# One table of stage times and the place of the blank rows, in a gated-delta layer with a mixture of experts

## The chip, the core and the metric

The kernel runs on one core of a Trainium2 chip. The metric is the device time of one execution in microseconds (us). A core has five engines with a queue of instructions each: TensorE (PE, with its weight loads shown as PEld), VectorE (DVE), ScalarE (ACT), GpSimd (POOL) and SyncE (SP), which here only starts DMA transfers. Engines wait for each other through semaphores alone: an instruction that waits holds everything behind it on its engine.

## The reference, cut to what matters

T = 2048 tokens of width 256, everything in fp32. Two sublayers, each on a layer norm of its input and added to it.

```
# 1: gated delta rule, 16 value heads (8 key heads), head width 64
qkv = silu(causal_conv4(x @ W_qkv.T));  z = x @ W_z.T
beta = sigmoid(x @ W_b.T);  g = -exp(A_log) * softplus(x @ W_a.T + dt_bias)
q, k = l2norm(q) / 8, l2norm(k)
for each token:  S = S * exp(g);  S += k (v - k S) * beta;  o = q S
y = rmsnorm(o) * norm_weight * silu(z);  out = y @ W_out.T
# 2: experts
h = rmsnorm(x) * norm_w;  scores = softmax(h @ router_w.T)
4 of 32 experts per token, weights normalized to 1
out = x + sum_4 w * (silu(h W1g) * (h W1u)) W2  +  the same with one shared expert of width 256
```

## The kernel before

**Chunks, blocks, pairs.** The recurrence is computed in 32 chunks of 64 tokens. Two chunks are a block of 128 tokens (16 blocks), two blocks a pair (8 pairs). The two halves of the 128 partitions hold two groups of heads. For a pair p the stages are, by name:

- proj, mul, tap, silu: projection on PE (L1428), and the convolution of four taps as one multiply on ACT (L932) and three multiply-adds on DVE (L1146), in eight parts of two tiles. ss (L1438) sums the squares of q and k on PE, ssq (L1153, L1156) moves the sums, rpow takes the power -0.5 on POOL (L773).
- kt, kn, kb, ke: keys turned to token rows (L1450), scaled, and turned back (L1461). kk (L1472) forms the products of keys with keys and queries.
- dload, nd, scan: the decay matrix of each chunk. dload brings rows of a table (SP, L649), nd is one product on POOL (L794), scan a running product on DVE (L1172). nt (L1183, L1184) multiplies kk by it.
- lg, lx, el, xt: the inverse of the lower triangle. el is 31 steps of two instructions (L807, L810) on POOL, each step waiting for the one before; for the first and last pair it is on DVE. xt (L1209, L1210) transposes its result.
- ta, pm, pe, tm, tc: two 32 x 32 quarters are merged into 64 x 64: pm (L1482) and tm (L1492) on PE, the copies on ACT (ta L974 and L977, pe L967, tc L984).

For each chunk n: v, ks, qs, u, ku, au on PE (L1503, L1511, L1521, L1531, L1541, L1550), with r, ue, oe on ACT, up, su on DVE, sd (L832) and kqs (L823) on POOL. These are the recurrence: each chunk needs the state of the one before. u needs tc of its pair.

For each block b: osq, nin, npow (POOL, L773), yn, yt (L1573), yg and op (L1580) give the layer's output, with z and zs (L1563, L1012) from the same pair. x2, lnp, xn, rmp, hh normalize it (lnp and rmp are powers on POOL). ht, htb, rt (L1588, L1023, L1595) give the router's logits, mx, ex, tk, rank, slot find each token's four experts and its row in each expert's list. send (POOL, L851) scatters the block's rows to the tensor slotted in DRAM, four indirect DMAs.

**Slotted and its blank rows.** Each expert owns STRIDE = 2176 rows of slotted. The expert phase reads whole tiles of 128 rows, so what follows an expert's last row must be a blank row (zeros and the number 1, which as a destination is out of use). Before, 17 DMAs of ACT (L923) write blank rows over a whole stretch of every expert's area, one at each block, ahead of the sends of that block; ACT waits for the landing of the previous one before it issues the next.

**The end.** "lists" works out from the counts which 95 tiles there are (DVE), "rows" and "table" bring their addresses to one row. SP waits for the table, for all sends and all blank rows, and then loads the tiles of rows (L708, xrow). PE runs 16 shared-expert tiles (L1644, L1665, L1676), of which the last four come behind the lists, and then the 95 tiles (L1631, L1653, L1665, L1678). Transposing tile 0 stands ahead of the last shared tile. Last, the four rows of each token are added.

**What sets the order.** There is no scheduler at run time. The tables STEADY, END_0 and END_1 give each stage of a pair a planned time in us, relative to the pair's start, which is PAIR = 93.38 us after the one before. schedule() sorts all stages of all pairs by time, and every engine's program is that one list, each engine taking the stages it has a part in. A time thus only decides who stands ahead of whom. PE's four working banks of PSUM are handed out in turn in that same order: each stage waits until the stage that held its bank has been read out.

## Time and profile before

| | |
|---|---|
| runs | 1122.57, 1125.41, 1113.13 us; median 1122.57 |
| profiled execution | 1120.57 us, its span 1118.8 us |
| mean granted TensorE clock | 0.875 of full speed |
| busy: PE, DVE, ACT, POOL | 960.8, 670.0, 490.4, 622.5 us |
| DMA | 165.32 MB, of which blank rows 17 x 4128 KB |
| HBM | 65.76 MB read, 101.55 MB written |
| chain that ended last | PE 51%, POOL 17%, DVE 12%, issue 8% |

The page follows one execution. Busy shares are a mean over stages with different limits; the timelines (start, duration, engine, line, operation, tiles, and in square brackets the idle time before with what ended it) show who waited. The granted clock is the share of full speed that TensorE was given. Between 105 and 745 us the same pattern comes back with each pair; from 869 us on the shared experts run, from 945 us the expert tiles.

### The profile page before, as it was taken

How to read it: one execution, taken by the hardware profiler on the slowest of the kernel's cores; microseconds unless marked ns; L12 is line 12 of the kernel's file. 1: busy time of each engine (PE TensorE's matmuls, PEld its weight loads, DVE VectorE, ACT ScalarE, POOL GpSimd, SP SyncE). 2: the span in 40 equal slices, each digit the busy share in tenths (PEclk: the TensorE clock that was granted, in tenths of full speed). 3: DMA queues.
4: the chain of work that ended last, by engine and by line, in shares of the span. 5: the costliest groups of instructions: out<-in, count | busy, mean ns of one | idle time of the engine just before them, and what ended most of it. 6: DMA issues, size and time to landing. Idle time of an engine off the chain costs nothing.

```text
span 1118.8 us, 31656 instructions
## 1 busy us (share of the span) xinstructions
PE 960.8 (86%) x12419; PEld 823.9 (74%) x12419; DVE 670.0 (60%) x1626; ACT 490.4 (44%) x938; POOL 622.5 (56%) x775
## 2 busy tenths in 40 slices
PE   4876899888998999889889989997488597999998
PEld 3764688787787878778877888786477255888887
DVE  6368948575765666486567657666924244444446
ACT  4533445354543545363444535352152322555552
POOL 3031148857875786688568748854404111565653
PEclk9788889789888978998887889889688798999999
DMA  6748027439466934966593581011133904445558
GB/s 243 211 94 208 1 59 196 141 75 269 128 181 147 267 108 115 236 170 176 133 282 89 128 215 40 24 45 30 39 152 129 360 26 137 129 148 149 155 181 296
DMA packets 181617, 165.32 MB, mean 148 GB/s; under 512 B 75219, under 2 KB 173916, under 8 KB 180576
## 3 DMA queue, kind: packets, MB, share of 16 engines
q10 hardware_dynamic: 70768, 72.65, 24.4%
...
HBM read 65.76 MB, written 101.55 MB: 150 GB/s over the span
## 4 chain that ended last, share of the span: by engine, by line
PE 51%; POOL 17%; DVE 12%; issue 8%; ACT 2%; DMA 2%; SPq 0%; DVEq 0%; POOLq 0%; ACTq 0%
PE ps L1653 7%; POOL arena L810 6%; PE ps L1563 5%; POOL arena L807 5%; DVE arena L1146 4%; PE ps L1678 4%; POOL nrm L773 4%; PE ps L1428 3%; PE ps L1580 3%; PE ps L1482 3%; PE ps L1492 3%; PE ps L1472 3%; PE ps L1461 2%; PE ps L1644 2%; PE ps L1438 2%
## 5 line engine op out<-in xcount | busy, mean ns | idle before, releaser
L1146 DVE SCALAR_TENSOR_TENSOR arena<-ps,cw,arena 128x256 f32<-128x256 f32 x384 | 155.3, 473 | 51.3 <-ACT arena L932 51.3
L1428 PE MATMUL ps<-work,arena 128*128 128x259 f32 x512 | 159.3, 467 | 16.1 <-DVE arena L1146 10.6
L1428 PEld LDWEIGHTS ps<-work,arena 128*128 128x128 f32 x512 | 115.4, 234 | 42.8 <-DVE arena L1146 12.1
L862 POOL DMA_INDIRECT picked<-work x95 | 94.3, 993 | 77.9 <-issue 57.1
L851 POOL DMA_INDIRECT slotted<-hr,slots x64 | 63.5, 993 | 101.4 <-DVE slots L1297 85.3
L810 POOL TENSOR_TENSOR arena<-arena 128x31 f32<-128x31 f32 (+15 forms) x186 | 109.9, 591 | 14.6
L1335 DVE TENSOR_TENSOR work<-work,ps 128x128 f32<-128x128 f32 (+1 forms) x111 | 34.0, 306 | 125.8 <-ACT work L1043 123.9
L807 POOL TENSOR_TENSOR arena<-arena 128x31 f32<-128x31 f32 (+15 forms) x186 | 95.0, 511 | 12.4
L1653 PE MATMUL ps<-arena,work 128*128 x380 | 97.8, 380 | 0.0
L932 ACT ACTIVATE arena<-ps,cw 128x256 f32<-128x256 f32 x128 | 58.0, 471 | 88.0 <-PE ps L1428 56.1
L832 POOL TENSOR_TENSOR work<-work,ec 128x512 f32<-128x512 f32 x32 | 33.9, 1058 | 89.2 <-PE ps L1521 71.2
L1043 ACT ACTIVATE work<-ps 128x128 f32<-128x128 f32 (+1 forms) x111 | 32.5, 292 | 100.3 <-PE ps L1644 54.0
L1653 PEld LDWEIGHTS ps<-arena,work 128*128 128x128 f32 x380 | 64.9, 190 | 4.9
L943 ACT ACTIVATE arena<-arena 128x512 f32<-128x512 f32 x64 | 40.2, 628 | 58.1 <-DVE arena L1146 57.8
L1563 PE MATMUL ps<-work 128*128 128x256 f32 x256 | 63.2, 404 | 0.0
L1580 PE MATMUL ps<-work 128*128 128x256 f32 x256 | 60.6, 391 | 1.2 <-DVE work L1240 1.2
L1563 PEld LDWEIGHTS ps<-work 128*128 128x128 f32 x256 | 53.3, 209 | 9.3
L794 POOL TENSOR_TENSOR work<-work,nbeta 128x512 f32<-128x512 f32 x32 | 40.6, 1271 | 35.1 <-DVE arena L1172 35.1
L773 POOL TENSOR_TENSOR nrm<-nrm,mhalf 128x16 f32<-128x16 f32 x16 | 49.9, 3117 | 17.9 <-DVE nrm L1227 17.8
L1678 PE MATMUL ps<-arena,work 128*128 x190 | 56.8, 382 | 0.0
L1580 PEld LDWEIGHTS ps<-work 128*128 128x128 f32 x256 | 50.1, 197 | 9.1 <-issue 1.6
L1037 ACT ACTIVATE work<-ps 128x256 f32<-128x256 f32 x95 | 36.5, 384 | 33.0 <-PE ps L1631 32.7
...
## 6 DMA issues: line engine op xcount, KB each, us to landing
slotted<-blank ACTq DMA_DIRECT2D x17, 4128.0 KB, 19.6
...
```

The lines of the kernel that those rows point to most:

```text
L773: g.tensor_tensor(out_, in_, mhalf[:, 0:in_.shape[1]], ALU.pow).then_inc(S[name], 1)
L807: g.tensor_tensor(t, nl[:, j + 1:H, j:j + 1].broadcast_to([P, rows, cols]), tl[:, j:j + 1, 0:cols].broadcast_to([P, rows, cols]), ALU.mult ...
L810: g.tensor_tensor(tl[:, j + 1:H, 0:cols], tl[:, j + 1:H, 0:cols], t, ALU.add).then_inc(S["el"], 1)
L851: g.indirect_dma_start(out=slotted, out_offset=bass.IndirectOffsetOnAxis(ap=slots[:, k:k + 1], axis=0), in_=hr[:, k, :], in_offset=None).t ...
L862: g.indirect_dma_start(out=picked, out_offset=bass.IndirectOffsetOnAxis(ap=to, axis=0), in_=yrow(j), in_offset=None, bounds_check=TOPK * T ...
L932: a.activation(ca[:, f % 2, i, :], from_[:, 0:W2], ACT.Copy, scale=cw[:, u, 0:1]).then_inc(S["mul_out"], 1)
L1146: v.scalar_tensor_tensor(out=acc_, in0=bank_of("proj", p, s_, i)[:, k:k + W2], scalar=cw[:, u, k:k + 1], in1=acc_, op0=ALU.mult, op1=ALU.a ...
L1428: ins = mm(to[:, 0:WX], wqkv[:, k, m:m + P], xt2[:, p % 3, k, :], start=k == 0, stop=k == KD - 1)
L1563: ins = mm(to[:, W2 * j:W2 * j + W2], wz[:, d, m:m + P], xt2[:, p % 3, d, TAPS - 1:TAPS - 1 + W2], start=d == 0, stop=d == KD - 1)
L1580: ins = mm(W3[:, 0:DIM], ygt[:, u, :], wo[:, u, :], start=u == 0, stop=u == UT - 1)
L1653: ins = mm(up_[:, 0:2 * I], ht[:, j % 2, k, :], arena[:, bass.ds(at_ + 2 * I * k, 2 * I)], start=k == 0, stop=k == KD - 1)
L1678: ins = mm(y, eat[:, n % 2, 0, :], arena[:, bass.ds(weights_at.pop(j) + 2 * KD * I, DIM)], start=True, stop=True)
```

## The change

Three things are changed; what is computed is the same.

1. The times in the three tables, and so the order. dload of chunk 0 is issued a pair ahead. The sends of a block, the state's decay sd and the powers lnp and rmp stand elsewhere on POOL. npow of the second block stands five steps of el sooner. z, pm and kt change places on PE. Two of the four scans move into the recurrence.
2. Sums of squares: 8 matmuls with 128 columns of weights and both columns of parind, where there were 32 of 64 columns with one. The result lies in another order, so ssq has four instructions.
3. The 17 writes of blank rows are gone. Behind the lists, 128 blank rows are written right behind each expert's last row: 4 by POOL as indirect DMAs, 12 by ACT and 16 by SP, whose addresses come from registers loaded from gap_first.

Two lines of the tables, and the rest of the code:

```diff
@@ -52,234 +53,231 @@
...
-    "dload": [(-48.4, 0), (-45.6, 1), (-41.7, 2), (-33.8, 3)],
...
+    "dload": [(-119.56, 0), (-41.66, 1), (-35.03, 2), (-34.38, 3)],
...
-    "send": [(199.1, 0), (235.3, 1)],
-    "blanks": [(199.2, 0), (235.3, 1)],
+    "send": [(212.28, 0), (235.3, 1)],
...
-BLANKS = {item: t for t, item in enumerate([item for item in SCHEDULE if item[0] in ("blank", "blanks")][:NB + 1])}
...
+        def fill_gaps(engine, kind, lo, hi):
+            for e in range(lo, hi, AHEAD):
+                n = min(AHEAD, hi - e)
+                rows_at = nc.values_load_multi_w_load_instructions(
+                    gap_first[0:1, e:e + n], engines=(kind,), min_val=0, max_val=E * STRIDE - P,
+                    skip_runtime_bounds_check_because="an expert has at most T rows of its STRIDE")[1]
+                for at_ in rows_at:
+                    engine.dma_start(slotted[bass.ds(at_, P), :], blank).then_inc(S["blank_sent"], 16)
...
+            sp.wait_ge(S["rows_out"], 1)
+            fill_gaps(sp, mybir.EngineType.SP, *GAPS["sp"])
             sp.wait_ge(S["table_out"], 1)
-            sp.wait_ge(S["sent"], 16 * TOPK * NB)
-            sp.wait_ge(S["blank_sent"], 16 * (NB + 2))
+            sp.wait_ge(S["sent"], 16 * (TOPK * NB + GAPS["pool"][1]))
+            sp.wait_ge(S["blank_sent"], 16 * (1 + E - GAPS["pool"][1]))
...
-                    pool.wait_ge(S["blank_sent"], 16 * (b + 2))
...
+                if name == "lists":
+                    pool.wait_ge(S["rows_out"], 1)
+                    for e in range(*GAPS["pool"]):
+                        g.indirect_dma_start(out=slotted, out_offset=bass.IndirectOffsetOnAxis(ap=gap_at[:, e:e + 1], axis=0),
+                                             in_=blank, in_offset=None).then_inc(S["sent"], 16)
...
-                if (name, *ix) in BLANKS:
-                    t = BLANKS[name, *ix]
-                    act.wait_ge(S["blank_sent"], 16 * (t + 1))
-                    act.dma_start(by_rank[t * P:(t + 1) * P, :, :],
-                                  blank.unsqueeze(1).broadcast_to([P, E, WIDE])).then_inc(S["blank_sent"], 16)
...
+                if name == "lists":
+                    act.wait_ge(S["rows_out"], 1)
+                    fill_gaps(act, mybir.EngineType.Activation, *GAPS["act"])
...
+                    for hp in range(2):
+                        for e in range(2):
+                            ins = v.tensor_scalar(to[half(hp), :, e, :], per[half(e), :, :, hp], EPS, factor, ALU.add, ALU.mult)
+                    ins.then_inc(S["ssq_out"], 1)
...
+                v.tensor_tensor(gap_first, total, expert_at, ALU.add)
+                done(v.scalar_tensor_tensor(out=hot[:, 0, :], in0=total, scalar=me, in1=expert_at, op0=ALU.add, op1=ALU.add))
+                v.tensor_copy(gap_at, hot[:, 0, :]).then_inc(S["rows_out"], 1)
...
-                    for c in range(4):
+                    for b in range(2):
                         for kt in range(KT):
-                            for hp in range(2):
-                                ins = mm(to[half(hp), KT * c + kt:KT * c + kt + 1], sq[:, kt, C * c:C * c + C],
-                                         parind[:, hp:hp + 1], start=True, stop=True)
+                            at_ = 2 * (KT * b + kt)
+                            ins = mm(to[:, at_:at_ + 2], sq[:, kt, P * b:P * b + P], parind, start=True, stop=True)
```

**Place 1: POOL, the end of the solve in pairs 1 to 6.** In the lists, L807 and L810 are the two halves of a step of el (L815 and L818 in the changed kernel). Before:

```order
L807 TENSOR_TENSOR arena<-arena 128x175
L810 TENSOR_TENSOR arena<-arena 128x7x25
L851 DMA slotted<-hr,slots 69760x258 x4
L807 TENSOR_TENSOR arena<-arena 128x156
L810 TENSOR_TENSOR arena<-arena 128x6x26
L807 TENSOR_TENSOR arena<-arena 128x135
L810 TENSOR_TENSOR arena<-arena 128x5x27
L807 TENSOR_TENSOR arena<-arena 128x112
L810 TENSOR_TENSOR arena<-arena 128x4x28
L807 TENSOR_TENSOR arena<-arena 128x87
L810 TENSOR_TENSOR arena<-arena 128x3x29
L832 TENSOR_TENSOR work<-work,ec 128x512
```

Now:

```order
L818 TENSOR_TENSOR arena<-arena 128x2x30
L815 TENSOR_TENSOR arena<-arena 128x31
L818 TENSOR_TENSOR arena<-arena 128x31
L781 TENSOR_TENSOR rn<-rin,mhalf 128x16
L781 TENSOR_TENSOR small<-small,mhalf 128x1
L858 DMA slotted<-hr,slots 69760x258 x4
L802 TENSOR_TENSOR work<-work,nbeta 128x512
L840 TENSOR_TENSOR work<-work,ec 128x512
L781 TENSOR_TENSOR small<-small,mhalf 128x1
L831 TENSOR_TENSOR work<-arena 128x512 x2
```

The sends (slotted<-hr,slots) stood between two steps, and the state's decay (work<-work,ec) between two later ones. Now both stand behind the last step, with rpow (rn), lnp (small) and an nd (nbeta) ahead of the decay, and rmp (small) behind it.

**Place 2: PE, from the last stages z and proj to tm, in a steady pair.** proj is L1428 (L1446), kt L1450 (L1467), pm L1482 (L1499), kb L1461 (L1478), ht L1588 (L1605), rt L1595 (L1612), tm L1492 (L1509). Before:

```order
L1563 MATMUL ps<-work 128x256 x8
L1428 MATMUL ps<-work,arena 128x259 x4
L1450 MATMUL ps<-ident,arena 64x64 x32
L1482 MATMUL ps<-arena 32x32 x64
L1461 MATMUL ps<-ident,work 64x64 x16
L1588 MATMUL ps<-ident,hr 128x128 x2
L1461 MATMUL ps<-ident,work 64x64 x16
L1595 MATMUL ps<-wr,htb 128x32 x2
L1492 MATMUL ps<-arena 32x32 x64
```

Now:

```order
L1580 MATMUL ps<-work 128x256 x8
L1446 MATMUL ps<-work,arena 128x259 x4
L1499 MATMUL ps<-arena 32x32 x64
L1467 MATMUL ps<-ident,arena 64x64 x32
L1478 MATMUL ps<-ident,work 64x64 x16
L1605 MATMUL ps<-ident,hr 128x128 x2
L1478 MATMUL ps<-ident,work 64x64 x16
L1612 MATMUL ps<-wr,htb 128x32 x2
L1509 MATMUL ps<-arena 32x32 x64
```

pm stands ahead of both kt, no longer behind them. ht and rt stay ahead of tm.

**Place 3: ACT, behind the last softmax of the router.** L1027 (L1034) is that exponential, L1043 (L1053) the silu of a shared-expert tile. Before:

```order
L1027 ACT_TABLE_LOAD
L1027 ACTIVATE rt,small<-rt,small 128x32
L1043 ACT_TABLE_LOAD
L1043 ACTIVATE work<-ps 128x256
L1049 ACTIVATE work<-ps 128x256
```

Now:

```order
L1034 ACT_TABLE_LOAD
L1034 ACTIVATE rt,small<-rt,small 128x32
L605 TENSOR_LOAD gap_first
L609 ISA
L609 DMA slotted<-blank 128x258
```

The pair of an ISA instruction (it sets the address) and a DMA comes eight times, then again a TENSOR_LOAD of registers and four more; only then comes the silu of the next shared tile. SP has the same two groups with eight pairs each.

## Rows read from the trace of the kernel before

**Rows 1.** The page, part 1: busy us, share of the span, instructions of each engine.

```profile
PE 960.8 (86%) x12419; PEld 823.9 (74%) x12419; DVE 670.0 (60%) x1626; ACT 490.4 (44%) x938; POOL 622.5 (56%) x775
```

**Rows 2.** Timeline of ACT: start us, us, engine, line, operation, tiles, count, [idle before].

```profile
150.01 2.40 ACT L984 ACTIVATE work<-ps 32x512 f32<-32x512 f32 x4 [2.48 <-PE ps L1492]
...
443.52 2.40 ACT L984 ACTIVATE work<-ps 32x512 f32<-32x512 f32 x4 [1.45 <-PE ps L1492]
...
474.52 0.84 ACT L932 ACTIVATE arena<-ps,cw 128x256 f32<-128x256 f32 x2 [6.55 <-DMA slotted<-blank]
...
643.75 2.40 ACT L984 ACTIVATE work<-ps 32x512 f32<-32x512 f32 x4 [1.91 <-PE ps L1492]
...
651.91 0.38 ACTq L923 DMA_DIRECT2D slotted<-blank  x1
...
743.65 2.40 ACT L984 ACTIVATE work<-ps 32x512 f32<-32x512 f32 x4 [1.53 <-PE ps L1492]
```

**Rows 3.** Timeline of POOL in one pair, 434 to 540 us.

```profile
497.70 2.91 POOL L773 TENSOR_TENSOR nrm<-nrm,mhalf 128x16 f32<-128x16 f32 x1
...
510.99 1.07 POOL L851 DMA_INDIRECT slotted<-hr,slots  x1 [0.24 <-issue]
...
515.88 0.47 POOL L807 TENSOR_TENSOR arena<-arena 128x156 f32<-128x156 f32 x1
...
519.68 1.04 POOL L832 TENSOR_TENSOR work<-work,ec 128x512 f32<-128x512 f32 x1
...
521.74 0.25 POOL L810 TENSOR_TENSOR arena<-arena 128x31 f32<-128x31 f32 x1
...
521.95 2.94 POOL L773 TENSOR_TENSOR rn<-rin,mhalf 128x16 f32<-128x16 f32 x1
...
524.88 1.03 POOL L794 TENSOR_TENSOR work<-work,nbeta 128x512 f32<-128x512 f32 x1
...
529.95 0.55 POOL L773 TENSOR_TENSOR small<-small,mhalf 128x1 f32<-128x1 f32 x1 [1.45 <-DVE small L1258]
```

**Rows 4.** Timeline of PE in the same pair.

```profile
462.04 1.20 PE L1511 MATMUL ps<-work 64*64 64x64 f32 x31 [2.08 <-issue]
...
491.84 2.03 PE L1438 MATMUL ps<-parind,arena 128*64 128x1 f32 x64
...
502.35 0.66 PE L1573 MATMUL ps<-ident,work 128*128 128x128 f32 x4 [2.22 <-DVE work L1233]
...
506.51 3.58 PE L1438 MATMUL ps<-parind,arena 128*64 128x1 f32 x64
...
529.34 3.69 PE L1482 MATMUL ps<-arena 32*32 32x32 f32 x123 [1.19 <-DVE arena L1146]
...
538.49 1.71 PE L1492 MATMUL ps<-arena 32*32 32x32 f32 x54
```

**Rows 5.** Busy us of each engine by stretch, then granted clock, DMA share, GB/s.

```profile
505.00:510.00 5.00, 4.94 (x71) 4.50 (x70) 4.56 (x13) 0.94 (x2) 4.43 (x8) 0.50 0.28 96
```

**Rows 6.** Groups by line, all of the span: busy us, mean ns, idle before.

```profile
L1438 PE MATMUL ps<-parind,arena 128*64 128x1 f32 x1024 | 42.2, 216 | 3.7 <-DVE arena L1146 3.7
...
L1573 PE MATMUL ps<-ident,work 128*128 128x128 f32 x128 | 23.5, 313 | 24.6 <-DVE work L1233 14.5 <-DVE work L1240 10.0
```

**Rows 7.** The end: timelines of DVE, PE, ACT and SP, 922 to 945 us.

```profile
928.94 0.17 DVE L1297 CAST slots<-slotf 128x4 uint32<-128x4 f32 x1
...
929.97 3.75 PE L1644 MATMUL ps<-arena,work 128*128 128x512 f32 x4 [2.04 <-DMA work<-base]
...
933.75 0.38 ACT L1043 ACTIVATE work<-ps 128x256 f32<-128x256 f32 x1 [8.46 <-PE ps L1644]
...
939.91 5.08 SPq L708 DMA_DIRECT2D work<-slotted  x9
...
942.09 0.44 PE L1631 MATMUL ps<-ident,work 128*128 128x128 f32 x2 [1.31 <-DMA work<-slotted]
```

**Rows 8.** The page, part 6: DMA issues, count, KB each, median us to landing.

```profile
slotted<-blank ACTq DMA_DIRECT2D x17, 4128.0 KB, 19.6
```

More of the change, by code:

```diff
@@ L63 @@
-    "scan": [(-29.1, 0), (33.5, 1), (34.8, 2), (36.6, 3)],
-    "tap": [(-25.7, 0), (-20.4, 1), (-17.6, 2), (-7.3, 3), (4, 4), (7.5, 5), (14, 6), (27.5, 7)],
-    "silu": [(-22.7, 0), (-17.4, 1), (-4.6, 2), (-3.3, 3), (7, 4), (10.6, 5), (17.1, 6), (37.8, 7)],
-    "ss": [(-6.7, 0), (8.5, 1)],
-    "ssq": [(-4.4, 0), (12.2, 1)],
-    "rpow": [(24.2, 0)],
+    "mul": [(-29.2, 0, 0), (-28.8, 0, 1), (-23.45, 1, 0), (-23.3, 1, 1), (-21.59, 2, 0), (-18.5, 2, 1), (-8.08, 3, 0), (-8, 3, 1),
+          (-2.58, 4, 0), (0.3, 4, 1), (1.3, 5, 0), (1.8, 5, 1), (12.8, 6, 0), (24.27, 6, 1), (25.48, 7, 0), (26.7, 7, 1)],
@@ L69 @@
+    "scan": [(-29.81, 0), (31.73, 1), (51.62, 2), (55.26, 3)],
+    "tap": [(-25.7, 0), (-20.4, 1), (-19.27, 2), (-7.18, 3), (1.39, 4), (3.64, 5), (14, 6), (27.5, 7)],
+    "silu": [(-24.9, 0), (-8.91, 1), (-4.08, 2), (-3.3, 3), (10.29, 4), (12.09, 5), (24.86, 6), (45, 7)],
+    "ss": [(-7.45, 0), (8.5, 1)],
+    "ssq": [(-3.41, 0), (6.81, 1)],
+    "rpow": [(24.31, 0)],
     "kt": [(27.3, 0), (28.5, 1)],
-    "kn": [(31.1, 0), (31.8, 1)],
+    "kn": [(31.1, 0), (34.3, 1)],
     "kb": [(34.2, 0), (35.9, 1)],
-    "ke": [(36.3, 0), (37.2, 1)],
@@ L127 @@
-    "blanks": [(199.2, 0), (235.3, 1)],
[8 rows of a table added]
+    "osq": [(150.6, 0), (177.16, 1)],
+    "nin": [(155.59, 0), (170.33, 1)],
+    "npow": [(154.61, 0), (177.68, 1)],
+    "yn": [(160.14, 0), (183.41, 1)],
+    "yt": [(162.8, 0, 0), (166.29, 0, 1), (185.87, 1, 0), (195.1, 1, 1)],
+    "yg": [(164.82, 0, 0), (166.56, 0, 1), (190.23, 1, 0), (191.91, 1, 1)],
+    "op": [(167.6, 0), (198.22, 1)],
+    "x2": [(167.83, 0), (199.22, 1)],
+    "xin": [(147.7, 0), (235.33, 1)],
+    "lnp": [(174.2, 0), (211.83, 1)],
@@ new lines @@
+    "xn": [(169.57, 0), (213.3, 1)],
+    "rmp": [(174.42, 0), (216.87, 1)],
+    "hh": [(179.56, 0), (219.52, 1)],
+    "base": [(156, 0), (184.04, 1)],
+    "hr": [(178.25, 0), (230.46, 1)],
+    "ht": [(176.54, 0), (222, 1)],
+    "htb": [(183.22, 0), (220.49, 1)],
+    "rt": [(181.26, 0), (223.7, 1)],
+    "mx": [(180.45, 0), (221.08, 1)],
+    "ex": [(187.66, 0), (230.92, 1)],
+    "tk": [(189.72, 0), (221.08, 1)],
+    "rank": [(195.44, 0), (228.28, 1)],
+    "slot": [(192.92, 0), (233.48, 1)],
@@ L138 @@
-    "scan": [(-29.1, 0), (33.5, 1), (34.8, 2), (36.6, 3)],
-    "tap": [(-25.7, 0), (-20.4, 1), (-17.6, 2), (-7.3, 3), (4, 4), (7.5, 5), (14, 6), (27.5, 7)],
-    "silu": [(-22.7, 0), (-17.4, 1), (-4.6, 2), (-3.3, 3), (7, 4), (10.6, 5), (17.1, 6), (37.8, 7)],
-    "ss": [(-6.7, 0), (8.5, 1)],
-    "ssq": [(-4.4, 0), (12.2, 1)],
-    "rpow": [(24.2, 0)],
+    "mul": [(-30.75, 0, 0), (-28.8, 0, 1), (-23.45, 1, 0), (-23.3, 1, 1), (-21.59, 2, 0), (-18.5, 2, 1), (-8.08, 3, 0), (-8, 3, 1),
+          (-2.58, 4, 0), (0.3, 4, 1), (1.3, 5, 0), (1.8, 5, 1), (12.8, 6, 0), (24.27, 6, 1), (25.48, 7, 0), (26.7, 7, 1)],
@@ L144 @@
+    "scan": [(-29.81, 0), (31.73, 1), (51.62, 2), (55.26, 3)],
+    "tap": [(-25.7, 0), (-20.4, 1), (-19.27, 2), (-7.18, 3), (1.39, 4), (3.64, 5), (14, 6), (27.5, 7)],
+    "silu": [(-25.17, 0), (-8.91, 1), (-4.08, 2), (-3.3, 3), (10.29, 4), (24.45, 5), (24.86, 6), (45, 7)],
+    "ss": [(-7.45, 0), (8.5, 1)],
+    "ssq": [(-3.41, 0), (6.81, 1)],
+    "rpow": [(24.31, 0)],
     "kt": [(27.3, 0), (28.5, 1)],
-    "kn": [(31.1, 0), (31.8, 1)],
+    "kn": [(31.1, 0), (34.3, 1)],
     "kb": [(34.2, 0), (35.9, 1)],
-    "ke": [(36.3, 0), (37.2, 1)],
@@ L213 @@
[L213 to L218 removed]
+    "mul": [(-29.2, 0, 0), (-28.8, 0, 1), (-23.45, 1, 0), (-23.3, 1, 1), (-21.59, 2, 0), (-18.5, 2, 1), (-8.08, 3, 0), (-8, 3, 1),
+          (-2.58, 4, 0), (0.3, 4, 1), (1.3, 5, 0), (8.93, 5, 1), (12.8, 6, 0), (24.27, 6, 1), (25.48, 7, 0), (26.7, 7, 1)],
@@ L219 @@
+    "scan": [(-29.48, 0), (31.73, 1), (51.62, 2), (55.26, 3)],
+    "tap": [(-25.7, 0), (-20.4, 1), (-19.27, 2), (-7.18, 3), (1.39, 4), (3.64, 5), (14, 6), (27.5, 7)],
+    "silu": [(-24.9, 0), (-8.91, 1), (-4.08, 2), (-3.3, 3), (4.41, 4), (12.09, 5), (24.86, 6), (45, 7)],
+    "ss": [(-11.2, 0), (8.5, 1)],
+    "ssq": [(-3.41, 0), (6.81, 1)],
+    "rpow": [(24.31, 0)],
     "kt": [(27.3, 0), (28.5, 1)],
-    "kn": [(31.1, 0), (31.8, 1)],
+    "kn": [(31.1, 0), (31.34, 1)],
     "kb": [(34.2, 0), (35.9, 1)],
-    "ke": [(36.3, 0), (37.2, 1)],
```

140 lines of the change are left out of this document (53 added, 87 removed), and 115 rows, old and new, of tables (END_0, END_1, STEADY).

## The prediction

> **What bounds the kernel now.** I read the page's busy shares first, then the ACT timeline for the rhythm of the pairs, then the POOL and PE timelines of one pair, then the last 40 us before the expert tiles.
>
> PE is busy for 86% of the span and POOL for 56% [rows 1]. No engine is full, so I look for the loop that returns to itself. Stage tc copies the merged triangular inverses of a pair of blocks, and its four copies at L984 mark each pair. The first is at 150.01, the seventh at 743.65 [rows 2]: 593.6 us for six periods, **98.9 us a period**. The loop runs from tc of one pair through two chunks of the recurrence, the last decay matrix (nt), the solve on POOL (31 steps "el", L807 and L810), the transpose xt on DVE, pm and tm on PE, to tc of the next.
>
> In the pair that begins at 443.52, the solve ends at 521.99 and the next tm (L1492) starts at 538.49 [rows 2 to 4]. Three things lie in that loop which the solve itself doesn't need:
> - the four sends of block 2p, from the end of the last step before them (510.75) to 515.88, 5.1 us, between steps 24 and 25 [rows 3];
> - the state decay sd, 1.0 us, between steps 28 and 29 [rows 3];
> - PE's order: pm (L1482) starts at 529.34 [rows 4], 7.4 us after the solve's end, since it stands behind the last projections and both kt, and takes banks that the last tap must free.
>
> PE in turn had lost time on the second block's output: npow of block 2p+1 runs at 497.70 behind step 18, and PE waits 2.22 us for what follows it [rows 3, 4]. After this stretch the granted clock reads 0.50, the 1.2 GHz level [rows 5], and the same 64 ss matmuls take 3.58 us at 506.51 against 2.03 us at 491.84 [rows 4].
>
> **The change, part by part.**
>
> 1. *Blank rows out of the pairs.* Seventeen writes of 4128 KB disappear. ACT did sit 6.55 us behind one of them at 474.52 [rows 2]. But the last one is issued at 651.91, and the period from 643.75 to 743.65, which has only its landing, takes 99.9 us [rows 2], no less than the mean of 98.9. So I cost their removal at **0**; the cover is the solve on POOL, which runs on while ACT and PE catch up. The stall of 2.08 us within the stream of PE at 462.04 [rows 4] is in the loop and falls under the blank traffic: 0 to 2.1 us a period if traffic causes it; I take 0 to 1 because nothing ties it to a transfer.
>
> 2. *Order within a pair.* Sends go behind the solve: −5.1. sd goes too: −1.0. One nd enters between steps 23 and 24: +1.0 (one takes 1.03) [rows 3]. kqs moves from before npow to behind step 0, inside the loop both times: 0. The matmuls ku now go ahead of au, about 1.0 us each: −1.0 at the first chunk. The solve thus ends 6.1 to 7.1 us sooner, at about 515.
>
>    Behind it POOL does rpow 2.9, lnp 0.55, the sends 5.1, nd 1.0, sd 1.0 and rmp 0.55, 11.1 us against 8.5 before (521.99 to 530.50) [rows 3]. rmp then ends at about 526. hh, ht, the second kb and rt stand before tm on PE. hh about 1.0 with its semaphores, ht 0.7, kb 2.0, rt 0.7: tm can start at about 530.4 instead of 538.49, **−8.1 us**.
>
>    PE has to keep up. pm no longer waits for the kt stages (2.1 us) and no longer for the banks of the last tap. With npow of the second block behind step 12 the wait of 2.22 us goes, as stage z also now stands there to fill. PE reaches pm by about 518 to 519 against 529.34, about when xt is done. The moved scans (1.2 us each on DVE) now lie between the recurrence's DVE steps, which had gaps of 1.4 to 1.8 us; I allow 1 us a period for their being in the way and for part 3. **Taken: −7 us a period**, bounds −3 (only the idle time and the ku turn) and −10 (all of −8.1, the stall, and 1 us by the clock). Six periods: **−42 us**.
>
> 3. *Sums of squares.* 64 records of PE become 16, each with 128 columns of weights. The old group takes 42.2 us for 1024 records, 2.6 us a stage; the nearest rows with a full 128x128 operand take 23.5 us for 128 records, 0.18 each [rows 6], so 16 cost 2.9 us. From the full-clock 2.03 to the half-clock 3.58 [rows 4] the old stage brackets that. Each evacuation on DVE becomes four instructions of about 0.16 us where there was one: +0.5 us, twice a pair. **0** in sum, bounds −1.7 to +0.5 a stage.
>    The Trainium skill (TensorE: Matmul & The Clock Gate, LDWEIGHTS) says that a load takes its columns divided by 1.2 GHz, whatever the rows. By it 64 loads of 64 columns are 3.4 us and 16 of 128 are 1.7, and the total would be some 20 us lower. The trace disagrees on the old form: 64 pairs in 2.03 us is 32 ns a pair, not 53.
>
> 4. *Opening and last pair.* Pair 0 has the new order of z, pm and kt but no output chain: −2 (0 to −5). In the last pair the solve is on DVE and its table changed little: −1 (0 to −3).
>
> 5. *Blank rows at the end: what is added.* The row counts are known just behind the last slots, 928.94 [rows 7], so rows_out comes at about 929.6 after three DVE instructions of 0.2. ACT then loads registers twice and issues 12 writes, SP 16. SP's later row loads are issued at 0.56 us each (5.08 for 9) [rows 7]; with two register loads, estimated at one issue each, ACT is held for 7.9 us, until about 937.5. Queued behind is the silu of shared tile 12, which ran at 933.75 [rows 7]: the remaining shared tiles, and with them the table, come 3.8 us later. The first row load was issued at 939.91; PE waited 1.31 us for it at 942.09 [rows 7], so there is **no slack left**: any delay of the blanks is exposed. 28 writes of 129 KB are 3.6 MB. The blank rows' own writes needed 19.6 us for 4128 KB [rows 8], so 17 us here: landed at about 947, first row at PE at about 950.5, +8.4. POOL's four go behind its last sends and end sooner. If instead only the issuing counts, the cost is +4; if the idle engine falls to 1.2 GHz, as where a first shared matmul group took 3.75 us at 929.97 [rows 7] against 1.9, add 2 to 3.5. **Taken: +9**, bounds +4 and +14.
>    The Trainium skill (DMA: Bandwidth & Descriptors, Anatomy of one DMA — SWDGE path) gives 2 us plus bytes over 436 GB/s. By it the same bytes land in about 10.5 us, the cost falls to some +4 and the total to 1080. No such rate shows on this kind of write here; the row decides.
>
> **Sum.** 0 − 42 + 0 − 2 − 1 + 9 = −36. The profiled execution took 1120.6 us (span 1118.8), 2 us under the median of three runs. It gives 1084.6; I say **1085 us**.
>
> **The rivals.**
> - *More than that, 1065 us (chance 0.12).* The second ss stage runs at full clock and is halved besides. For: 3.58 against 2.03 in one pair. 10 us a period, 60 + 3 − 8 = −55. The page's rule on loads would land here too. Against: pm, kb and kk run in a stretch of low clock whatever stands before them.
> - *PE only, 1109 us (0.20).* The solve ends sooner but PE doesn't reach pm in time, being 86% busy [rows 1]; 3 us a period: −18 − 3 + 9 = −12. For: pm already started 7.4 us behind the solve, so PE, not POOL, was the later one there.
> - *No gain in the pairs, 1130 us (0.07).* Each moved wait comes back elsewhere; only the end's +9 stays.
> - *Slower, 1146 us (0.06).* The sends now stand ahead of rmp on POOL, and tm stands behind ht and rt on PE. If the solve is not shortened by at least 2.6 us (11.1 − 8.5), rmp and with it tm come later than now: 2.7 us × 6 = 16, plus 9. It decides if nt of the last chunk or xt comes late, for example behind the moved scans.
>
> **How the numbers follow.** My forecast has 0.55, with −5 to −9 a period and the end's bounds: 1071 to 1098. The range takes that, the PE case and most of the high case: 1062 to 1114. The runs before spread over 1.1%, so 1% (1111 to 1134) is about what can be told. Faster by more: 0.55 + 0.12 + 0.12 of the PE case = 0.79. Within: 0.08 of the PE case and most of the case without gain, 0.14. Slower: 0.07.
>
> **What would show it.** The L984 marks should be about 92 us apart (about 89 right, 96 if PE binds), also in the period that had no blank write. The sends should stand behind the last step, the four starting 3.5 us after it. pm should begin within 1 us of xt's end. At the end, PE should wait 5 to 8 us for the first row load, with ACT issuing for 7 to 8 us before it. Prediction fails if the marks stay 98 apart, or if PE's wait for rows is above 15 us.

## The result: slower by 4.8%

The changed kernel takes 1172.99 us (median of 10 runs, 1164.39 to 1177.71) against 1120.56 us of the kernel before on the same chip: ratio 1.0475, 95% interval 1.043 to 1.0521. I had forecast 1085 us, and my range ended at 1114. In the trace the loss lies in the pairs first: the line that marks them (tc, now L991) comes 103 us apart in the pair that [rows 2 to 4] show, where I expected 92. ACT's timeline, columns as in [rows 2]:

```profile
464.43 2.41 ACT L991 ACTIVATE work<-ps 32x512 f32<-32x512 f32 x4 [1.52 <-PE ps L1509]
...
567.70 2.40 ACT L991 ACTIVATE work<-ps 32x512 f32<-32x512 f32 x4 [2.15 <-PE ps L1509]
```

The marks divide the 52.6 us by which the span grew (1118.8 to 1171.4). The opening takes 5.4 us more (155.38 for 150.01). The six periods take 24.0 more (617.6 for 593.6). The last pair takes 8.8 more (92.0 for 83.2); the way from its tc to the last slots takes 102.1 us in both. From the last slots to the first expert tile on TensorE it is 12.8 more (26.0 for 13.2), and behind that 1.6.

Page part 1 of the changed kernel, which answers to [rows 1]:

```profile
PE 973.7 (83%) x11651; PEld 826.0 (71%) x11651; DVE 722.8 (62%) x1677; ACT 494.1 (42%) x940; POOL 622.5 (53%) x779
```

PE and POOL do nearly the same work in a longer span. DVE, which got 51 more small instructions, is busy 52.8 us longer. That is the figure to be suspicious of. The small instructions behind the new sums of squares account for 7.7 us of it (10.4 for 2.7), and 24.2 us lie in one group of part 5 (busy, mean ns), the scans, which took 45.5 us in all before:

```profile
L1187 DVE TENSOR_TENSOR_SCAN arena<-arena,work 128x512 f32<-128x512 f32 x32 | 69.7, 2184 | 0.9 <-POOL work L802 0.9
```

The timelines of POOL, DVE and PE at the last chunk's scan, which the change put between up (L1229) and su (L1234) of the recurrence:

```profile
478.31 1.06 POOL L840 TENSOR_TENSOR work<-work,ec 128x512 f32<-128x512 f32 x1
479.30 2.50 POOL L831 TENSOR_TENSOR work<-arena 128x512 f32<-128x512 f32 x2
481.76 1.03 POOL L802 TENSOR_TENSOR work<-work,nbeta 128x512 f32<-128x512 f32 x1
...
477.05 0.69 DVE L1229 TENSOR_TENSOR work<-ps,ndb 128x512 f32<-128x512 f32 x1 [0.39 <-PE ps L1548]
477.66 6.23 DVE L1187 TENSOR_TENSOR_SCAN arena<-arena,work 128x512 f32<-128x512 f32 x1
483.81 0.66 DVE L1234 TENSOR_TENSOR work<-work,ps 128x512 f32<-128x512 f32 x1
...
484.61 1.56 PE L1528 MATMUL ps<-work 64*64 64x64 f32 x32 [3.27 <-DVE work L1234]
```

The scan takes 6.23 us and ends 1.1 us after POOL's string sd, kqs, kqs, nd has ended (482.79), so about its own length after it. By the records the scan began before the string (477.66 for 478.31, under the last send) and still ended behind all of it. The state's update waits behind it, and PE 3.27 us for that. It is 6.2 us in five pairs, 5.24 in one. Two further stalls of PE are new, each in front of work that was ready:

```profile
513.33 0.69 PE L1605 MATMUL ps<-ident,hr 128*128 128x128 f32 x2 [3.00 <-DVE hr L1279]
515.85 3.58 PE L1456 MATMUL ps<-parind,arena 128*128 128x2 f32 x16
...
532.51 0.70 PE L1590 MATMUL ps<-ident,work 128*128 128x128 f32 x4 [3.87 <-DVE work L1255]
...
552.50 3.83 PE L1499 MATMUL ps<-arena 32*32 32x32 f32 x128 [0.27 <-ACT work L1019]
...
563.85 1.36 PE L1509 MATMUL ps<-arena 32*32 32x32 f32 x42
```

The first is the transpose ht, now ahead of the value transposes and the sums of squares. The second is yt, which waits for a gated half that stands behind the top-k stage tk on DVE. pm comes 88.1 us behind tc, 85.8 before. The solve's last step ended at 539.97, 75.5 us behind tc, against 78.5 before [rows 2, 3]: it did gain 3 us, and nothing came of it.

The first stall costs more than its 3 us. Windows around it (busy us of PE, PEld, DVE, ACT, POOL, then granted clock, DMA share, GB/s):

```profile
505.00:513.00 8.00, 5.33 (x51) 4.14 (x49) 5.34 (x13) 2.81 (x4) 6.52 (x11) 0.97 0.39 92
513.00:516.00 3.00, 2.67 (x19) 2.01 (x19) 1.65 (x5) 2.09 (x4) 3.00 (x1) 0.50 0.46 114
516.00:520.00 4.00, 4.00 (x28) 3.98 (x30) 1.43 (x4) 0.47 (x1) 3.61 (x7) 0.50 0.00 0
520.00:525.00 5.00, 5.00 (x70) 4.73 (x67) 1.32 (x8) 2.03 (x5) 4.45 (x8) 0.73 0.33 83
```

Behind the idle time the granted clock is 0.50, the 1.2 GHz level, for 7 us and more (513 to 520), and the sums of squares take 3.58 us in it; the pair's second ones, at 536.39, take 1.84.

The end, on DVE, ACT, SP and PE, answers to [rows 7]:

```profile
967.09 0.17 DVE L1312 CAST slots<-slotf 128x4 uint32<-128x4 f32 x1
...
968.69 11.13 ACTq L609 DMA_DIRECT2D slotted<-blank  x12
...
968.71 13.82 SPq L609 DMA_DIRECT2D slotted<-blank  x16
...
982.14 0.69 PE L1682 MATMUL ps<-ident,work 128*128 128x128 f32 x2 [8.81 <-DVE work L1353]
...
990.98 0.91 SPq L716 DMA_DIRECT2D work<-slotted  x2
...
993.07 0.44 PE L1648 MATMUL ps<-ident,work 128*128 128x128 f32 x2 [4.49 <-DMA work<-slotted]
```

SP issues its 16 gap writes in 13.82 us, 0.86 each, and the first row load follows 8.45 us later, when the last write has landed. ACT is held for 11.13 us; the shared blocks stand behind it and PE idles 8.81.

### The profile page after: what moved, and what is told of

Same layout as the page of the kernel before. It is cut to its first block, busy times and chain, and to the rows that moved or that the text cites. A ratio compares the mean times of both kernels' runs of the same rounds, so it can differ in the third digit from the quotient of the medians.

```text
span 1171.4 us, 30252 instructions
## 1 busy us (share of the span) xinstructions
PE 973.7 (83%) x11651; PEld 826.0 (71%) x11651; DVE 722.8 (62%) x1677; ACT 494.1 (42%) x940; POOL 622.5 (53%) x779
## 4 chain that ended last, share of the span: by engine, by line
PE 58%; DVE 20%; issue 11%; ACT 3%; POOL 3%; DMA 2%; SPq 1%; DVEq 0%; ACTq 0%; POOLq 0%
PE ps L1670 7%; PE ps L1446 5%; PE ps L1580 4%; PE ps L1597 4%; DVE arena L1156 4%; DVE arena L1187 4%; PE ps L1695 4%; PE ps L1528 3%; PE ps L1538 3%; PE ps L1456 3%; PE ps L1548 3%; PE ps L1509 3%; PE ps L1661 2%; PE ps L1489 2%; PE ps L1558 2%
## 5 line engine op out<-in xcount | busy, mean ns | idle before, releaser
L1156 DVE SCALAR_TENSOR_TENSOR arena<-ps,cw,arena 128x256 f32<-128x256 f32 x384 | 155.8, 474 | 30.0 <-ACT arena L939 29.8
L1446 PE MATMUL ps<-work,arena 128*128 128x259 f32 x512 | 145.8, 424 | 18.2 <-DVE arena L1156 12.4
L858 POOL DMA_INDIRECT slotted<-hr,slots x64 | 68.8, 1076 | 127.3 <-DVE slots L1312 111.3
L1446 PEld LDWEIGHTS ps<-work,arena 128*128 128x128 f32 x512 | 100.8, 209 | 39.1 <-DVE arena L1156 14.1
L818 POOL TENSOR_TENSOR arena<-arena 128x31 f32<-128x31 f32 (+15 forms) x186 | 108.0, 581 | 14.6
L939 ACT ACTIVATE arena<-ps,cw 128x256 f32<-128x256 f32 x128 | 57.1, 469 | 117.2 <-PE ps L1446 83.2
L815 POOL TENSOR_TENSOR arena<-arena 128x31 f32<-128x31 f32 (+15 forms) x186 | 96.6, 520 | 12.9 <-DVE arena L1205 0.7
L1670 PE MATMUL ps<-arena,work 128*128 x380 | 97.8, 380 | 0.0
L1580 PE MATMUL ps<-work 128*128 128x256 f32 x256 | 75.8, 450 | 8.6 <-DVE arena L1156 8.5
L1580 PEld LDWEIGHTS ps<-work 128*128 128x128 f32 x256 | 57.2, 229 | 21.8 <-DVE arena L1156 11.5
L1053 ACT ACTIVATE work<-ps 128x128 f32<-128x128 f32 (+1 forms) x111 | 32.5, 293 | 91.6 <-PE ps L1670 46.1
L1187 DVE TENSOR_TENSOR_SCAN arena<-arena,work 128x512 f32<-128x512 f32 x32 | 69.7, 2184 | 0.9 <-POOL work L802 0.9
L1528 PE MATMUL ps<-work 64*64 64x64 f32 x1024 | 45.2, 251 | 21.1 <-DVE work L1234 21.0
L1597 PE MATMUL ps<-work 128*128 128x256 f32 x256 | 60.2, 389 | 1.8 <-DVE work L1255 1.8
L1528 PEld LDWEIGHTS ps<-work 64*64 64x64 f32 x1024 | 41.6, 164 | 25.4 <-issue 24.9
L781 POOL TENSOR_TENSOR rn<-rin,mhalf 128x16 f32<-128x16 f32 x8 | 23.6, 2948 | 66.5 <-DVE rin L1171 66.5
```

The lines of the kernel that those rows point to most:

```text
L781: g.tensor_tensor(out_, in_, mhalf[:, 0:in_.shape[1]], ALU.pow).then_inc(S[name], 1)
L815: g.tensor_tensor(t, nl[:, j + 1:H, j:j + 1].broadcast_to([P, rows, cols]), tl[:, j:j + 1, 0:cols].broadcast_to([P, rows, cols]), ALU.mult ...
L818: g.tensor_tensor(tl[:, j + 1:H, 0:cols], tl[:, j + 1:H, 0:cols], t, ALU.add).then_inc(S["el"], 1)
L858: g.indirect_dma_start(out=slotted, out_offset=bass.IndirectOffsetOnAxis(ap=slots[:, k:k + 1], axis=0), in_=hr[:, k, :], in_offset=None).t ...
L1156: v.scalar_tensor_tensor(out=acc_, in0=bank_of("proj", p, s_, i)[:, k:k + W2], scalar=cw[:, u, k:k + 1], in1=acc_, op0=ALU.mult, op1=ALU.a ...
L1187: v.tensor_tensor_scan(d, d, nd[:, c % 2, :], 0.0, ALU.mult, ALU.add).then_inc(S["scan_out"], 1)
```

## The experiments

The kernel before took between 1114.1 and 1119.2 us beside the various runs, so the ratio to it is compared, with the mean period from first to seventh mark in the profile (before 98.9, changed 102.9). The moves are edits of numbers in the stage tables.

| kernel | us | ratio, interval | period |
|---|---|---|---|
| changed | 1172.99 | 1.0475 (1.043–1.0521) | 102.9 |
| order_only | 1180.69 | 1.0634 (1.0556–1.0711) | 107.5 |
| order_before | 1116.48 | 1.0037 (1.0004–1.007) | 95.2 |
| ss_only | 1119.75 | 1.0005 (0.9968–1.0042) | 98.4 |
| blanks_end | 1118.68 | 0.9986 (0.9958–1.0015) | 95.5 |
| blanks_spread | 1109.05 | 0.9943 (0.9903–0.9984) | 97.1 |
| scan_sooner | 1149.69 | 1.0359 (1.028–1.0438) | 99.4 |
| pool_parted | 1190.25 | 1.0733 (1.0649–1.0816) | 106.2 |
| pe_order | 1151.38 | 1.0247 (1.0181–1.0312) | 99.1 |
| scan_and_pe | 1127.36 | 1.0073 (1.0032–1.0114) | 95.2 |
| scan_and_ht | 1124.61 | 1.0072 (1.0038–1.0106) | 96.4 |
| scan_and_tk | 1138.30 | 1.0235 (1.0173–1.0297) | 98.1 |
| scan_moved | 1119.59 | 1.0058 (1.0028–1.0088) | 96.2 |
| gaps_off_act | 1126.98 | 1.0117 (1.0052–1.0183) | 95.5 |
| gaps_hidden | 1121.96 | 1.0079 (1.0044–1.0114) | 95.5 |
| order_hidden | 1106.59 | 0.9917 (0.989–0.9945) | 95.5 |
| send_late | 1106.56 | 0.9927 (0.9899–0.9955) | 95.3 |

**Which part of the change costs.** First the order against all the rest.

```diff
 # order_before: the changed kernel with the tables of the kernel before
-STEADY, END_0, END_1   (new order)
+STEADY, END_0, END_1   (order before, without "blank" and "blanks")
```

> The changed kernel with all three stage tables of the kernel before (less the blank rows' stages): what is left of the change is the sum of squares in 8 matmuls, its four small DVE operations, the blank rows at the end and none in the pairs. Theory A (the order costs the periods 24 us, the last pair 9, the opening 5, and the end pays 13 for the gap rows): the periods are back at 98 to 99 us, the end stays at 24 to 26 us from the slots to the first tile; 1121 + 13 = about 1134, 1130 to 1138. Rival (the new sum of squares or the missing blank writes cost the pairs, not the order): 1155 or more.

The order costs nearly all of it: with the order before, the rest of the change stands at 1.0037. By the periods the new order costs 7.7 us a pair (102.9 for 95.2). Its periods of 95.2 us were no part of my expectation; something in that rest gains 3.7 us a pair. The end is 13.8 us longer from the slots to the span's end (203.7 for 189.9).

```diff
 # order_only: the kernel before with the changed tables, blank stages kept
-STEADY, END_0, END_1   (order before)
+STEADY, END_0, END_1   (new order, "blank" and "blanks" at their old times)
```

> The kernel before with the changed kernel's stage tables; its blank writes stay in the pairs, at the times they had, and its old sum of squares and its end stay. Theory A (the order is what costs): periods of 102 to 104 us, the last pair and the opening longer as in the changed kernel; 1121 + 38 = 1155 to 1162. Rival (the order alone gains, as I forecast, and its loss comes only together with the new sum of squares or the end): 1080 to 1095.

It is slower even than the whole change and than the 1155 to 1162 that I expected; the rival is dead. In its periods the blank writes cost 4.6 us (107.5 for 102.9), in the old order 3.7 (98.9 for 95.2), by one profile each; whether the new order bears them worse isn't shown.

```diff
 # ss_only: the kernel before with
-for c in range(4): ... mm(to[half(hp), ...], sq[:, kt, C*c:C*c+C], parind[:, hp:hp+1])
+for b in range(2): ... mm(to[:, at_:at_+2], sq[:, kt, P*b:P*b+P], parind)
 # blanks_end: the kernel before without BLANKS, with GAPS and fill_gaps
```

> The kernel before with only the new sum of squares (8 matmuls of two columns in place of 32 pieces, four small DVE operations in place of one); its order, its blank writes and its end stay. The kernel with the order before and all the rest of the change had periods of 95.6 us where the kernel before has 98.9, 3.3 us less: this run and the next say which of the two parts that is. If the blank writes were what cost it: this run is within 3 us of the kernel before, periods 98 to 99. If the sum of squares was: periods near 95.6 and 15 to 20 us less than before, since the end is unchanged.

> The kernel before with only its blank rows moved: none in the pairs, the gap rows at the end; its order and its old sum of squares stay. If the blank writes cost the pairs 3.3 us each: periods of 95.6 to 96 us, an end 13 to 18 us longer, so within 5 us of the kernel before. If the sum of squares was what gained: periods of 98 to 99 and a time 12 to 18 us above before.

The sums of squares are worth nothing that the runs can tell, as forecast. The blank writes are worth 3.4 us a period, and the end takes that back. Where they cost is partly seen in the waits of PE (line waited for, releaser: us in total, times, longest) that have no releaser. Of blanks_end these are all:

```profile
PE ps L1383 <- issue: 3.5, 1, 3.5
PE ps L1531 <- issue: 3.2, 1, 3.2
PE ps L1541 <- issue: 2.5, 1, 2.5
```

Together 9.2 us, and none of it in the six periods (25, 757 and 810 us). The kernel before has 22.7 us of them, 12.2 in the six periods, beside 24.1 us in which ACT waits for the last blank write.

```diff
 # blanks_spread: the kernel before with
-    "blank": [(-30.4,)],
+    "blank": [(-14.0,)],
```

> The kernel before with one of its three blank writes of a pair issued 16 us later in the pair, so that each write has landed (19.6 us) before the next is asked for on ACT; before, ACT stood at 6 to 7 us for the one before in four places (24.1 us in all), and TensorE had 21.7 us of stalls with no releaser, of which 9.2 us are left without the pairs' blank writes. If ACT's hold is what the blank writes cost the pairs (3.3 us each): the periods fall to 96 to 97 us and the time by 10 to 18 us. If their traffic is (TensorE stalls that no wait explains): the periods stay at 98 to 99 and the time within 4 us of before.

In between. ACT's waits for blanks are gone, the period falls by 1.8 us to 97.1, and PE's stalls without a releaser stay (23.1 us, 13.9 in the six periods). So about half of the 3.4 us was ACT held, and half stays as long as the bytes are moved; the stalls go and come with the writes, but by what way a write stalls PE isn't shown. The gain is 6 us, not 10 to 18.

**The long scan.**

```diff
 # scan_sooner: the changed kernel, all tables
-    "scan": [..., (51.62, 2), (55.26, 3)],
+    "scan": [..., (51.62, 2), (51.7, 3)],
```

> The changed kernel with one stage moved in its tables: the scan of a pair's last chunk stands two DVE stages sooner (right behind the scan of chunk 2, ahead of that chunk's decay product, where GpSimd is not in its string of four full-width products). Nothing else is changed. Theory A (DVE is kept out by GpSimd's string, so the scan of 1.2 us takes 6.23 us, and the recurrence and TensorE wait for it): the scan falls to 1.2 to 1.9 us, each of the six periods loses 3 to 5 us, the median falls by 20 to 30 us, to 1143 to 1153. Theory B (the periods are set by TensorE's own order, its half clock and its waits, and the long scan lies beside them): within 5 us of 1173, though the scan is short. Theory C (a scan is long wherever it stands in the recurrence): it stays at 5 to 6 us in its new place, and the time at 1173.

No scan is over 1.98 us now, POOL's string is unchanged, and the period falls by 3.5 us. Theories B and C fall. The scan now runs ahead of the whole string, so it wasn't waiting for a result of it. The time lies where theory A had it, but the kernel before ran faster beside it (1114.1 us): by the ratio the gain is 1.2%, some 13 us, and not 20 to 30.

```diff
 # pool_parted: the changed kernel, first seven pairs
-    "kqs": [..., (149.26, 3)],
+    "kqs": [..., (154.0, 3)],
```

> The changed kernel with one GpSimd stage moved in its tables: the two products of queries and keys of the last chunk come behind the state decay that follows them, so that GpSimd's string beside the long scan is two products (about 2 us) and not four (4.5 us); the scan stays where it is. Theory A (GpSimd's unbroken string keeps the scan out until it ends): the scan falls from 6.23 us to 3 to 4 us, each period by 2 to 3 us if the products are not missed where they were, the median by 10 to 18 us. Theory B (TensorE's order sets the period): within 5 us of 1173. Theory C (the scan is long for its own place, by whatever DVE did before it): the scan stays at 6.23 us.

The scan follows POOL's string, untouched itself: with the string cut to sd and nd (488.47 to 490.52) it takes 3.78 us and again ends 1.1 us behind it. But the kernel gets slower. The two products, now behind the next decay, run straight ahead of npow on POOL, which comes late, and PE waits 3.63 us for a state update at 504.25. It shows what holds the scan, and is no repair; of the 10 to 18 us that I expected nothing came.

```diff
 # scan_moved: order_before, all tables
-    "scan": [(-29.1, 0), (33.5, 1), (34.8, 2), (36.6, 3)],
+    "scan": [(-29.1, 0), (33.5, 1), (49.7, 2), (55.26, 3)],
```

> The kernel order_before (the order of before, all else of the change; periods of 95.6 us, 1116.5) with only the scans of the last two chunks moved into the recurrence, the last one between the state product and the state's update, as in the changed kernel. Theory A (a full-width scan on DVE stands until GpSimd's string of products ends, wherever that meets): the last scan takes 4 to 6 us, and since TensorE waits for the update behind it, each of six periods grows by 2.5 to 4 us: 1131 to 1142. Rival (the long scan was a feature of the new order's other moves): it takes 1.2 to 2.3 us and the time stays within 5 us of 1116.

This is the fault put into the sound order, and it shows in part of the pairs only. POOL and DVE at the same place of two of its pairs:

```profile
449.66 1.05 POOL L837 TENSOR_TENSOR work<-work,ec 128x512 f32<-128x512 f32 x1
450.66 2.48 POOL L828 TENSOR_TENSOR work<-arena 128x512 f32<-128x512 f32 x2
453.11 1.03 POOL L799 TENSOR_TENSOR work<-work,nbeta 128x512 f32<-128x512 f32 x1
...
450.28 4.95 DVE L1184 TENSOR_TENSOR_SCAN arena<-arena,work 128x512 f32<-128x512 f32 x1
...
548.77 1.04 POOL L837 TENSOR_TENSOR work<-work,ec 128x512 f32<-128x512 f32 x1 [0.47 <-issue]
549.77 3.42 POOL L828 TENSOR_TENSOR work<-arena 128x512 f32<-128x512 f32 x2
...
550.20 1.91 DVE L1184 TENSOR_TENSOR_SCAN arena<-arena,work 128x512 f32<-128x512 f32 x1
```

Where the scan starts during sd it takes 4.95 us and that period is 98.3 us. Where it starts 0.4 us into the products, it takes 1.91 and POOL's products 3.42 instead of 2.48: POOL waits this time, and that period is 95.6. Two of seven scans are long, and the time (1.0058) can't be told from order_before's (1.0037), where I expected 15 us or more: the expectation was wrong in how many, and the rival in that there are none. A long scan costs a period about 2.7 us; whether it is long goes with when it arrives within the string. Why DVE gets in between in the one case and not in the other isn't settled.

The Trainium skill (SBUF — State Buffer, "SBUF: two separate sides") says that a DVE operation with two SBUF inputs and a GpSimd operation that reads SBUF take one port pair as an exclusive lock, for the whole instruction. That each waits in turn agrees with the two cases above. A wait over four of GpSimd's instructions goes beyond one instruction's lock.

**The stalls in PE's order.**

```diff
 # pe_order: the changed kernel, STEADY;  scan_and_pe: with scan_sooner's edit too
-    "ht": [(176.54, 0), ...],
+    "ht": [(180.0, 0), ...],
-    "tk": [(189.72, 0), ...],
+    "tk": [(192.0, 0), ...],
 # scan_and_ht, scan_and_tk: scan_sooner's edit and one of these two
```

> The changed kernel with two entries of its table for the first six pairs moved: the transpose of the first block's FFN input (it waits 3.0 us on TensorE, with ready matmuls behind it) behind the value transposes, the sum of squares and the query products, and the first block's top-k behind the second block's gated halves on DVE (TensorE waits 3.87 us for one of these). The long scan stays. Theory A (scan and TensorE's stalls add up): the two waits go, 4 to 6 us in each of five or six periods, the median at 1140 to 1152. Theory D (the six microseconds are slack: the solve on GpSimd and what follows it set the period's end): within 6 us of 1173.

> The changed kernel with the scan of the last chunk two DVE stages sooner and TensorE's two stalls taken away (both edits above). Theory A: the gains add up, from 1149.7 of the scan alone down to 1120 to 1130, periods of 93 to 95 us, which is under the 95.6 us of the order before: then the new order had only these two faults. Theory D: within 6 us of 1150.

> The kernel scan_sooner (1149.7) with only the transpose of the first block's FFN input moved behind ready matmuls on TensorE. It waited 3.0 us in each pair. If each stall costs its length: 3 us by 6 pairs, 1130 to 1136. If the top-k's stall carries it: 1146 to 1150.

> The kernel scan_sooner (1149.7) with only the first block's top-k moved behind the second block's gated halves on DVE. TensorE waited 3.3 us in each pair for one of these. If each stall costs its length: 1129 to 1136; if the transpose's stall carries it: 1146 to 1150. With both edits 1127.4 was measured, 22 us less.

Theory A holds for the sum: the scan gives 1.2% and the two stalls 2.3% by themselves, both 4.0%, of the 4.4% between the changed kernel and order_before. The single stalls don't add up: on top of the scan, ht alone gives 2.9%, tk alone 1.2% (its interval overlaps that of scan_sooner), both 2.9%. By the ratios ht is worth some 5 us a pair, more than the 3.0 it waited; by the profiles it is worth 3.0 (99.4 to 96.4), but the profiled execution of scan_and_ht was the longest of its ten. Ready work now fills its place. Windows of scan_and_ht there, columns as above:

```profile
484.00:488.00 4.00, 3.91 (x36) 3.24 (x35) 3.31 (x7) 2.36 (x4) 3.08 (x5) 1.00 0.75 180
488.00:492.00 4.00, 4.00 (x61) 3.54 (x62) 2.65 (x7) 3.00 (x6) 3.92 (x4) 0.57 0.32 82
492.00:496.00 4.00, 3.65 (x32) 2.91 (x29) 3.17 (x10) 2.17 (x5) 3.69 (x5) 1.00 0.36 99
```

The sums of squares (486.57) run at the full clock and take 1.92 us where they took 3.58 in scan_sooner. The clock falls here too, but later and for about 4 us, where it was 8 and more in the changed kernel. How much of the 2.9% is the clock and how much the wait, no run separates. With ht moved, tk's stall costs nothing that the runs can tell.

My expectation of 93 to 95 us for the periods is met in the first five but for one (93.4 to 95.6, on the mean 94.4, against 95.1 in order_before). The sixth takes 98.9, so over all six the repaired new order is as good as the old one (95.2), not better. Of the span, 3.5 us are gained in the first five periods and 8.9 lost in the opening, the last two pairs and the end; ht and tk were moved in the first six pairs' table alone.

**What the sends are worth.**

```diff
 # send_late: order_hidden (below), STEADY
-    "sd": [(115, 0), ...],        "send": [(199.1, 0), ...],
+    "sd": [(123.37, 0), ...],     "send": [(212.28, 0), ...],
```

> The kernel order_hidden (1106.6) with only the first block's sends and the next pair's first state decay moved behind the solve on GpSimd, in the first six pairs. My forecast's step (5.1 us of sends and 1.0 of decay leave the solve's path, and the path sets the period): periods of 90 to 91 us, 1075 to 1082. Rival (TensorE is busy 88.8 of 95.6 us in a period, with 0.7 to 1.4 us waits only: it is the bound, and the solve has slack to its row exchange): within 6 us of 1106, and TensorE's waits move from the solve's side to nowhere.

Nothing (0.9927 against 0.9917). POOL, DVE and PE of one pair of send_late, tc at 434.33, and then of order_hidden, tc at 436.98:

```profile
502.95 2.92 POOL L778 TENSOR_TENSOR rn<-rin,mhalf 128x16 f32<-128x16 f32 x1
508.11 0.42 DVE L1260 TENSOR_TENSOR row<-xin,ps 128x256 f32<-128x256 f32 x1 [4.62 <-PE ps L1594]
509.31 1.23 DVE L1221 STREAM_TRANSPOSE arena<-arena 128x1024 f32<-128x1024 f32 x1
516.48 3.75 PE L1496 MATMUL ps<-arena 32*32 32x32 f32 x125 [1.19 <-DVE arena L1153]
```

```profile
513.07 2.94 POOL L778 TENSOR_TENSOR rn<-rin,mhalf 128x16 f32<-128x16 f32 x1
513.14 1.25 DVE L1221 STREAM_TRANSPOSE arena<-arena 128x1024 f32<-128x1024 f32 x1
520.10 3.85 PE L1496 MATMUL ps<-arena 32*32 32x32 f32 x128 [1.20 <-DVE arena L1153]
```

The solve (it ends where L778 begins) is done 68.6 us behind tc instead of 76.1, 7.5 us sooner. But xt (L1221) stands on DVE behind x2 (L1260), which waits 4.62 us for PE's output projection, and pm (L1496) behind PE's own order and the last tap. pm starts 82.2 us behind tc for 83.1. Seven and a half microseconds became one.

**The end.**

```diff
 # gaps_off_act: scan_and_pe with the first edit; gaps_hidden: with both;
 # order_hidden: order_before with both
-GAPS = {'pool': (0, 4), 'act': (4, 16), 'sp': (16, 32)}
+GAPS = {'pool': (0, 12), 'act': (12, 12), 'sp': (12, 32)}
-SOON = max(NB - 4, 1)
+SOON = max(NB - 8, 1)
```

> The kernel scan_and_pe with the end's gap writes taken from ACT: 12 by GpSimd (1.26 us each), 20 by SP (0.86 us each). ACT's hold of 11 us goes, and with it TensorE's idle 8.5 us before the down projection of a shared block; but the last write is issued 4 to 5 us later, and the first tile's rows wait for its landing. If the landing of the last write sets the end (as TensorE's 6.1 us wait for the rows behind it says): 2 to 6 us slower than scan_and_pe's 1127. If ACT's hold sets it: 5 to 8 us faster.

> As gaps_off_act, and besides only 8 of the shared expert's 16 blocks are worked off before the last lists (12 before), so that 8 instead of 4 stand behind them, beside the gap writes. If the end pays because TensorE has nothing to do while the gap rows are written and land (12.8 us more from the slots to the first tile): the four blocks of 2.8 us leave the stretch where TensorE was packed with them and fill the hole: 6 to 11 us faster than scan_and_pe, about 1118. If the last slots do not come sooner without them (the chain of small steps sets it): within 3 us of gaps_off_act.

> The kernel order_before (the order of before, all else of the change) with the same two edits at the end. Its periods are 95.6 us and its end was 14 to 17 us longer than before's. If the end can be hidden as above: 6 to 11 us off its 1116.5, about 1108, which is 1% under the kernel before; if not, 1117 to 1120.

Without ACT, PE's two idle times of 8.5 and 6.1 us become one of 14.89, and the time is the same to what the runs can tell (1.0117 for 1.0073): the last landing sets the first tile. With eight shared blocks left for that hole, PE waits 3.25 us for the rows in gaps_hidden. In order_hidden the hole is full. Its SP and PE:

```profile
903.56 12.56 SPq L606 DMA_DIRECT2D slotted<-blank  x20
926.49 3.49 SPq L713 DMA_DIRECT2D work<-slotted  x7
...
928.61 0.44 PE L1645 MATMUL ps<-ident,work 128*128 128x128 f32 x2 [0.50 <-DMA work<-slotted]
```

The slots are ready 94.6 us behind the last tc, 104.6 in order_before. With the new order that gain is less (98.5 for 102.2), since PE idles 9.22 us for the FFN input there, and the time is no better than scan_and_pe's (1.0079 for 1.0073), where I expected 6 to 11 us. order_hidden, at 1106.59 us and a ratio of 0.9917, beats both kernels, the one before by 0.8%: the order before, the new sums of squares, the blank rows at the end, none of them on ACT, and four more shared blocks beside them. Which of the two edits gives its 1.2% on order_before no run tells; in the new order neither the first alone nor both together gained anything.

## Why the prediction was wrong

- **Part 1, blank rows cost nothing in the pairs: wrong, −3.4 us a period (blanks_end).** I took the period from 643.75 to 743.65 as free of blanks [rows 2] since only a landing fell in it. One period was no control: it took 99.9 us, but the same period takes 95.8 in blanks_spread, also with one write in it, and 95.9 in blanks_end with none. Why it was long before is open. I counted ACT's 6.55 us once and covered them with POOL's solve.
- **Part 2, the order, −7 us a period: this is the step that failed, in its sign.** It measured +7.7 (102.9 in the changed kernel, 95.2 in order_before). Three of its terms fell.
  - *The −8.1 through the solve.* I let an earlier end of the solve move pm and tm one for one. send_late shows 7.5 us on POOL giving 1 at pm. I had the evidence in hand: 7.4 us between the solve's end and pm in [rows 3, 4]. I used it as a share that could be saved, against my own rival "PE only", which was the right reading of it. The wait written beside pm named a tap, not xt.
  - *"The moved scans lie in gaps of 1.4 to 1.8 us; I allow 1 us."* I costed them at 1.2 us, their length where POOL was silent. The scan took 6.23 us beside POOL's string, worth 3.5 us a period (scan_sooner).
  - *PE's place in the order.* I wrote that PE would reach pm by 518 to 519, 75 us behind tc, having summed what left its queue; it took 88.1. I never asked which of the moved matmuls would head the queue before its operand was there. Two did, and repairing them was worth 3.8 us a period (pe_order); with the scan repaired, ht alone is all of it that the runs can tell.
- **Part 3, sums of squares: 0, right** (ss_only 1.0005). They took 3.58 us at 515.85 at the lower clock, exactly as the old 64 did, and 1.84 at 536.39, where the old took 2.03 at the full clock [rows 4]. In ss_only the group falls from 42.2 us to 38.2. My 2.9 us is neither of the two lengths, but lies between them. By the rule of the Trainium skill (TensorE: Matmul & The Clock Gate, LDWEIGHTS) the new stage takes 1.7 us, by estimate. The trace agrees with that at the full clock (1.84); the saving of 1.7 us a stage did not come, since the old stage took 2.03 there and not the rule's 3.4.
- **Part 4, opening −2 and last pair −1: wrong, +5.4 and +8.8.** The same tables set these stretches: in order_before the opening is 150.9 us and the last pair 84.2. The last pair holds a scan of 5.24 us in the changed kernel; with the scans short (scan_sooner) it takes 87.8, 4.2 less, and the opening stays at 155.8. What costs the opening its 5 us, no experiment took apart.
- **Part 5, the end +9: right in kind, low by 4 to 5.** The slots-to-end time grew by 14.4 us. An issue took 0.86 us on SP and 0.93 on ACT, where I took the 0.56 of the row loads; landing behind the last issue took 8 us. That made 22.3 us from the first write to the landing of the last, where I had 17.
- **The slower rival (1146)** said that it decides if something comes late "behind the moved scans". That was the place, though not the mechanism: I thought of their order on DVE, not of their length. Nothing I wrote went as far as 1173.
